# Two attentions with routed experts: another table of places for the side work

**Trace summary.** The page is one execution under the profiler, slowest core; times in us unless marked ns, Lnnn a source line. Parts: engine busy times, 40 slices in busy tenths (PEclk is TensorE's granted clock), DMA queues, the critical chain, the costliest instruction groups (busy, mean ns, idle before and its releaser), DMA issues.

```text
span 1666.3 us, 32299 instructions
## 1 busy us (share of the span) xinstructions
PE 1229.4 (74%) x8800; PEld 699.5 (42%) x8913; DVE 1150.1 (69%) x3236; ACT 781.9 (47%) x1814; POOL 502.9 (30%) x465
## 2 busy tenths in 40 slices
PE   2588888889887199942467778787878788629993
PEld 1244444445443199941122323232323222219993
DVE  5676786787773566634778788878888788256764
ACT  0155555455555044412256666566666566504441
POOL 3210322322222245532423233424341401224551
PEclk9899999999998599965679999889999999959996
DMA  3321202202200278811220202121211210027885
GB/s 120 106 116 61 89 25 74 92 22 73 92 15 15 90 205 243 247 56 59 65 75 23 80 28 87 43 71 33 81 51 51 62 40 15 14 90 213 244 250 157
DMA packets 114820, 148.79 MB, mean 89 GB/s; under 512 B 17256, under 2 KB 84080, under 8 KB 114525
## 3 DMA queue, kind: packets, MB, share of 16 engines
q1 hardware_dynamic: 85256, 82.75, 15.8%
q10 hardware_dynamic: 20736, 47.49, 10.6%
q0 software_dynamic: 8704, 17.06, 2.9%
HBM read 99.69 MB, written 48.07 MB: 89 GB/s over the span
## 4 chain that ended last, share of the span: by engine, by line
PE 50%; DVE 20%; issue 11%; ACT 9%; DMA 4%; SPq 2%; ACTq 1%; POOL 1%; DVEq 0%; another core or an unknown queue 0%; POOLq 0%
PE ps L1583 8%; PE ps L1422 8%; PE ps L1596 8%; PE ps L1406 7%; PE ps L1388 6%; DVE negmax L1208 5%; ACT shared L698 4%; DMA stacks<-maxparts 2%; PE ps L1448 2%; PE ps L1509 2%; PE ps L1391 1%; SPq L473 1%; PE ps L1409 1%; DVE xn L889 1%; ACT oT L706 1%
## 5 line engine op out<-in xcount | busy, mean ns | idle before, releaser
L1208 DVE TENSOR_REDUCE negmax<-ps 128x1 f32<-128x512 f32 (+3 forms) x864 | 551.1, 662 | 208.7 <-PE ps L1391 113.8
L698 ACT ACTIVATE shared<-ps 128x512 f32<-128x512 f32 (+3 forms) x1024 | 500.7, 519 | 407.7 <-PE ps L1409 211.6
L1388 PE MATMUL ps<-stacks 128*128 128x512 bf16 (+3 forms) x969 | 322.6, 360 | 108.2 <-DVE negmax L1208 67.6
L1406 PE MATMUL ps<-stacks 128*128 128x512 bf16 (+3 forms) x967 | 335.6, 359 | 90.2 <-ACT shared L698 61.4
L1422 PE MATMUL ps<-shared,vones 128*16 128x512 f32 (+3 forms) x2048 | 241.7, 545 | 5.1 <-ACT oT L706 1.6
L1388 PEld LDWEIGHTS ps<-stacks 128*128 128x128 bf16 x1024 | 103.0, 101 | 305.0 <-DVE negmax L1208 204.0
L1406 PEld LDWEIGHTS ps<-stacks 128*128 128x128 bf16 x1024 | 101.5, 100 | 263.1 <-ACT shared L698 198.6
L609 POOL DMA_INDIRECT expert_lists<-rec_out,slots x128 | 126.6, 989 | 243.4 <-DVE rec_out L1174 208.4
L669 POOL DMA_INDIRECT expert_rows<-shared,row_ids x144 | 141.1, 980 | 177.0 <-DVE shared L1330 153.5
L1583 PE MATMUL ps<-shared 128*128 128x128 f32 x1152 | 158.0, 282 | 14.3 <-ACT shared L810 14.3
L815 ACT ACTIVATE shared<-ps,shared 128x128 f32<-128x128 f32 x288 | 89.9, 363 | 164.9 <-PE ps L1583 148.1
(11 more groups left out here) (190 smaller groups left out, 1479.5 us busy)
## 6 DMA issues: line engine op xcount, KB each, us to landing
shared<-in_wstream ACTq DMA_DIRECT2D x144, 322.0 KB
part_blocks<-parts SPq DMA_DIRECT2D x96, 144.0 KB
stacks<-part_blocks SPq DMA_DIRECT2D x64, 216.0 KB
part_blocks<-parts SPq DMA_DIRECT2D x96, 128.0 KB
stacks<-part_blocks SPq DMA_DIRECT2D x64, 192.0 KB
shared<-expert_lists SPq DMA_DIRECT2D x144, 66.0 KB
ystage<-expert_rows SPq DMA_DIRECT2D x16, 256.0 KB, 5.3
shared<-expert_rows SPq DMA_DIRECT2D x16, 256.0 KB
```

The source lines that it names most:

```text
L698: nc.scalar.activation(probs[:, quad % 4, h, 0:w], ps[:, SBANKS + i % EBANKS, 0:w], ACT.Exp, scale=SCALE).then_inc(s["exp_done"], 1)
L1208: nc.vector.tensor_reduce(negmax[:, half, :].rearrange("p (g t q) -> p g t q", g=2, q=NT)[:, g, h0:h0 + nh, q], ps[:, i % SBANKS, 0:nh * w ...
L1388: mm = nc.tensor.matmul(ps[:, i % SBANKS, o:o + w], qstacks[odd][:, first_tile(g) + h, q * P:(q + 1) * P], kstacks[odd][:, first_head(g) + ...
L1406: mm = nc.tensor.matmul(st[:, 0:S - q0], kstacks[odd][:, first_head(g) + h, kt * P:(kt + 1) * P], qstacks[odd][:, first_tile(g) + h, q0:S] ...
```

**Old kernel.**

- median of 3 runs: 1667.45 us (1666.82 to 1670.15)
- the profiled execution: 1668.29 us, its span 1666.3 us
- mean granted TensorE clock: 0.891
- TensorE busy: 1229.4 us (74%)
- VectorE busy: 1150.1 us (69%)
- ScalarE busy: 781.9 us (47%)
- GpSimd busy: 502.9 us (30%)
- chain that ended last: TensorE 50%, VectorE 20%, issue 11%, ScalarE 9%, DMA 4%

**Computes.**

```python
x = x + attn_a(layernorm(x))   # 16 heads of 8, rope, causal softmax, no bias
x = x + ffn(layernorm(x))      # softmax over 8 experts, top 2, relu MLP 128-512-128, gates renormalised
x = x + attn_b(layernorm(x))   # hyperbolic, not causal, see below
x = x + ffn(layernorm(x))

def attn_b(h):
    h_tan = log_map0(h, curv)                      # arcsinh(nc)/nc * h
    q_tan, k_tan, v_tan = heads(h_tan @ W.T + bias)
    q_hyp, k_hyp = exp_map0(q_tan), exp_map0(k_tan)  # sinh(nc)/nc * v, per head
    q_time = sqrt(1 / curv + sum(q_hyp**2)); k_time = sqrt(1 / curv + sum(k_hyp**2))
    logits = -(q_hyp @ k_hyp.T - q_time * k_time.T) / sqrt(8)
    return merge(softmax(logits) @ v_tan) @ wo_w.T + wo_b
```

**Patch.** The diff puts new numbers into the table of places. In the first attention the projections stand sooner (the fourth at 1.04 for 1.28), the norm of batch b + 3 ends at 0.34 for 1.50, and the logits stand at 1.40 for 1.34. In the second attention the output projection, second norm, routing and ranks stand sooner (ranks at 1.36 for 1.70), and so does the log map (its logarithm at 1.32 for 1.56). SyncE writes the second part ahead of the maxima rows of the next half, and loads expert rows ahead of the stacks. GpSimd takes the first attention's norm power first in a batch.

```diff
--- before.py
+++ after.py
@@ -84,15 +84,15 @@
 
 SCORES_END = 0.86
 PLACE = {
-    "a": {"oT0": 0.20, "oT1": 0.31, "oT2": 0.42, "oT3": 0.53, "onormT": 0.66, "oproj": 0.78, "rstd2": 1.02,
-          "norm2T": 1.20, "rec": 1.22, "logits": 1.34, "rexp": 1.62, "rank": 1.76,
-          "vproj": 0.24, "normT": 0.38, "proj0": 0.60, "proj1": 0.88, "proj2": 1.12, "proj3": 1.28, "rstd": 1.50,
+    "a": {"oT0": 0.20, "oT1": 0.30, "oT2": 0.40, "oT3": 0.51, "onormT": 0.64, "oproj": 0.77, "rstd2": 0.96,
+          "norm2T": 1.09, "rec": 1.11, "logits": 1.40, "rexp": 1.62, "rank": 1.78,
+          "vproj": 0.24, "normT": 0.36, "rstd": 0.34, "proj0": 0.52, "proj1": 0.70, "proj2": 0.90, "proj3": 1.04,
           "vcopy1": 0.16, "vcopy0": 1.16},
-    "b": {"oT0": 0.20, "oT1": 0.31, "oT2": 0.42, "oT3": 0.53, "onormT": 0.66, "oproj": 0.78, "rstd2": 1.02,
-          "norm2T": 1.17, "rec": 1.19, "logits": 1.30, "rexp": 1.56, "rank": 1.70,
-          "vproj": 0.23, "normT": 0.33, "proj0": 0.42, "proj1": 0.52,
-          "square": 0.60, "root": 0.74, "sinh": 0.92, "hypT0": 1.12, "hypT1": 1.24, "hypT2": 1.36, "hypT3": 1.48,
-          "rows": 0.98, "rstd": 1.20, "nc": 1.40, "ln": 1.56,
+    "b": {"oT0": 0.18, "oT1": 0.27, "oT2": 0.36, "oT3": 0.45, "onormT": 0.54, "oproj": 0.63, "rstd2": 0.84,
+          "norm2T": 0.93, "rec": 0.95, "logits": 1.02, "rexp": 1.24, "rank": 1.36,
+          "vproj": 0.23, "normT": 0.31, "proj0": 0.40, "proj1": 0.50,
+          "square": 0.58, "root": 0.70, "sinh": 0.88, "hypT0": 1.08, "hypT1": 1.20, "hypT2": 1.32, "hypT3": 1.44,
+          "rows": 0.94, "rstd": 1.07, "nc": 1.20, "ln": 1.32,
           "vcopy1": 0.16, "vcopy0": 1.16}}
 ACT_FIRST = ("rec", "rexp", "ln", "square", "root", "sinh", "vcopy0", "vcopy1")
 LAG = {"pe": 0.0, "act": 0.015, "dve": 0.03}
@@ -474,18 +474,18 @@
                         "j t (q n) -> j (t q) n", n=P), maxparts[:, half, j, :]).then_inc(s["maxrows"][half], 16)
 
             def batch(ph, b, odd, prev, following):
+                if following >= 3 and ph == "b":
+                    load_rows(b + 3, False)
                 if following >= 1:
                     for half in range(2):
                         stack(ph, b + 1, 1 - odd, half, not prev)
-                if following >= 3 and ph == "b":
-                    load_rows(b + 3, False)
                 max_rows(ph, b, odd, 1)
                 if following >= 2:
-                    write_parts(ph, b + 2, False, (0,))
+                    write_parts(ph, b + 2, False, (0, 1))
                 if following >= 1:
                     max_rows(ph, b + 1, 1 - odd, 0)
                 if following >= 2:
-                    write_parts(ph, b + 2, False, (1, 2))
+                    write_parts(ph, b + 2, False, (2,))
 
             def attention(ph):
                 if ph == "b":
@@ -617,16 +617,17 @@
 
             def batch(ph, b, odd, prev, following):
 
+                if following >= 3 and ph == "a":
+                    rstd_of(ph, 0, b + 3, "norm_var", "norm_rstd")
                 if following >= 3 and ph == "b":
                     add_expert_rows(b + 3)
                 if following >= 2 and ph == "b":
                     sinh_series(b + 2)
                 if prev:
                     rstd_of(ph, 1, b - 1, "norm2_var", "norm2_rstd")
-                if following >= 3:
+                if following >= 3 and ph == "b":
                     rstd_of(ph, 0, b + 3, "norm_var", "norm_rstd")
-                    if ph == "b":
-                        log_roots(b + 3)
+                    log_roots(b + 3)
                 if following >= 2:
                     split(pool, pool_chain[ph], ph, b + 2, False)
                 if prev:
```

**After the run.** New time over old: 1.0077, so slower.

The changed kernel takes 1680.62 us (median of 6 runs, 1676.42 to 1686.48) where the kernel before takes 1667.78 us (6 runs): the ratio is 1.0077, with a 95% interval of 1.006 to 1.0094. It is slower by 12.8 us. The profiled execution has a span of 1680.5 us and a mean granted clock of 0.899.

What follows compares the result with a forecast made beforehand. Bound: lockstep of TensorE, VectorE and ScalarE, none saturated, with VectorE stretched by GpSimd's split. Per batch 1.9 us plus 4.5 us, in five batches 32 us; two thirds credited, some 21 us, giving 1646 us, between 1624 and 1664.

Steps and rivals of the forecast that it cites:

- The step that failed: Second attention: routing, ranks and log map end near place 1.45, when the split is only about to begin.
- The mechanism itself: Both attentions: GpSimd's split stretches VectorE's SBUF-to-SBUF operations, not maxima; 2.05 and 3.55 us in the chain of waits.
- The term of the first attention: First attention: the 128x32 comparison, 2.06 us inside the split and 0.19 after; about 1.9 us per batch, five batches.
- the credit of two thirds: Both attentions: TensorE and ScalarE also set the pace, so about two thirds of 32 us, some 21 us, is credited.
- the prediction's 4.5 us: Second attention: two tiny routing operations of 1.37 and 3.54 us, each 0.19 outside the split; 4.5 us per batch.
- The way to the other side: Both attentions: late norm power plus packed side work starve TensorE, 3 us a batch, near 1675 us; chance of slower 0.10.
- a norm power behind the scatters: First attention: power first on GpSimd behind eight scatters, wanted by VectorE at 0.37; part of 3 us a batch.
- dense side work between 1.02 and 1.45: Second attention: more side work packed there helps starve TensorE; part of the same 3 us a batch.
- SyncE's earlier part writes and row load are off the path: SyncE: two part writes and earlier row load cost nothing, as stacks are needed half a batch later.

Runs made afterwards that it cites:

- the first attention's part alone: The kernel before with only the first attention's new places (row "a") and its norm power first on GpSimd: 1662.34 us, ratio 0.9951.
- the second's alone: The kernel before with only the second attention's new places (row "b"), SyncE's order as before: 1687.99 us, ratio 1.011.

**Why the prediction was wrong.**

The prediction gave 1646 us, between 1624 and 1664, and faster; the kernel took 1680.62 us, slower by 12.8 us.

The main cause of the measured outcome: in the second attention the last steps of the ranks (the slots of the tokens in their experts' lists) on VectorE were placed so that they fall into GpSimd's split, the three long instructions in which GpSimd makes the second and third part of queries and keys. There each waits for the rest of a GpSimd instruction. In one batch these are 3.63, 1.22 and 4.03 us for casts and an addition of 4 or 8 columns, 8.4 us more than they need, where the kernel before lost 5.6 us in that half to three other small operations. With the ranks alone moved back behind the split (1.76 for 1.36) the kernel took 1639.6 us, 41.0 us less. Its five second halves with routing are 43.0 us shorter together; such waits are 28.7 us less in them, and TensorE's busy time for the same work is about 15 us less, at a higher granted clock.

Against the kernel before, these waits grew by 8.8 us (36.8 for 28.0 in the five halves). The five halves grew by 15.5 us and the first halves of the same batches by 5.2 us, so a part of the loss is not in the waits themselves, and what makes it up was not tested.

The step that failed was that in the second attention routing, ranks and the log map end near place 1.45, when the split is only about to begin (places run from 0 to 2 over the two halves of a batch). Routing and log map did; the ranks did not. The split begins when ScalarE has made the last copy of the hyperbolic parts, whose place is 1.44, and the pieces behind the ranks' place of 1.36 are taken one or two behind each maximum, so that they run on through three maxima to beyond it. In the trace ScalarE's last copy ended at 1054.06 us, the split began at 1054.30 us and VectorE reached the first of the casts 0.45 us later, at 1054.75. In batch 5, which has no norm and no log map, VectorE was a little ahead: only one cast was caught (3.43 us), and its half is 39.8 us long where the four before it have 46.7 to 48.5. The prediction should have counted the pieces against the maxima up to the split; and since each piece that is caught costs as much as one that is freed gains, it should have given that miss the price of the whole gain.

The mechanism itself was right in the main: casts, scalar and two-input operations from SBUF to SBUF on VectorE that meet the split stop for it, maxima do not, and such a stop is on the path. It was told too widely, as a reduction from SBUF to SBUF took its usual 0.15 us inside GpSimd's cast (at 1062.74 us in the kernel before). The batch without routing shows the gain that was meant: before, the log map's last three steps took 1.27, 1.53 and 3.62 us in the split, about 6.0 us too long; after, they lie ahead of it and that half is 5.9 us shorter (39.53 to 33.67). The Trainium skill draws the same line in SBUF — State Buffer, section "Who interferes with whom": VectorE's copies, casts and scalar operations in their two-port modes, and any VectorE instruction with two SBUF inputs against a GpSimd instruction that reads SBUF, compete for one port pair, "Issue order, not op shape, decides who blocks", and a reduction doesn't compete on this chip. The traces agree: the cast that began 0.45 us after GpSimd's subtraction ended at 1058.38 us beside GpSimd's 1058.36, and reductions inside the split took 0.15 to 0.18 us.

The term of the first attention was too small. The prediction took 1.9 us a batch there, one stretched comparison, and credited two thirds. Without the norm wait a batch took 29.9 + 26.0 = 55.9 us where it was 28.2 + 31.3 = 59.5: 3.6 us, nearly twice that. More than one operation had been stretched. In the kernel before, behind the comparison of 2.06 us (0.19 us outside the split), the split also held these:

```profile
175.60 0.68 DVE L1103 TENSOR_TENSOR rt<-rt,const 128x32 f32<-128x32 f32 x1
...
176.89 2.39 DVE L889 TENSOR_SCALAR xn<-x,moments,rstd 128x128 f32 x4
```

The first takes 0.19 us outside the split, and the four of the second row take 1.11 us in the kernel after. That makes 1.87 + 0.49 + 1.28 = 3.6 us, all of which was gained. So the credit of two thirds was too small too: here, and in the half without routing, what the waits cost came back whole (3.6 for 3.6 us, and 5.9 for 6.0). In the second attention the prediction's 4.5 us left out a third operation of 1.16 us; the kernel before lost 5.6 us a batch there.

The way to the other side was named with two mechanisms, 3 us a batch together, and 1675 us. The first, a norm power behind the scatters, is real: VectorE waited 4.99 and 4.82 us in two batches for it, and with the norm's end alone moved from 0.34 to 0.70 the kernel took 1669.19 us, 11.4 us less. The second, that dense side work between 1.02 and 1.45 starves TensorE, is not what cost most of the time, since all of that but the ranks' steps stayed in place in the kernel that took 1639.6 us. That 1675 lies near the 1680.62 us measured is therefore luck: the larger cause is in neither mechanism.

That SyncE's earlier part writes and row load are off the path held as far as it was seen: the first attention's part alone gained 6.6 us, the second's alone lost 19.0 us, and the sum, 12.4 us, leaves 0.4 us for SyncE's order and all else, with an uncertainty of some 8 us. SyncE's order was not run alone.

With both numbers moved (the ranks to 1.76, the norm's end to 0.70), the rest of the table as it is, the kernel took 1630.89 us, 0.9763 of the time of the kernel before. So the change carries a gain larger than was forecast, and two of its places turn it into a loss.

**What to carry to other kernels.**

A short VectorE instruction that began inside a long GpSimd one cost either nothing (maxima, reductions) or the rest of GpSimd's instruction (casts, scalar and two-input operations in SBUF), so take VectorE's SBUF work out of such a stretch as a whole, and check in the trace where its last piece really lands, not where the table puts it. When an operation is moved sooner, ask what its helper engine has still to finish: GpSimd's power was one microsecond of work behind eight scatters and their completion. A stop of some microseconds on TensorE cost more than itself (4.93 us made a half 6.4 us longer), since the half around it then ran in part at the lower clock; and a change made of several moves is best measured part by part, because here -6.6 and +19.0 us lay under one +12.8.

**What the runs showed of the hardware.**

- A cast of 128x4 on VectorE took 3.63 us when it met a GpSimd instruction of 4.06 us, and 0.16 us in the kernel with the later ranks; it ended with GpSimd's instruction to within 0.04 us. A reduction inside the split took 0.15 us, a maximum out of PSUM 0.69 us, as outside it.
- Bringing such waits from 8.4 to 1.6 us in a half of 46.94 us made it 9.7 us shorter, with TensorE's granted clock at 0.98 for 0.89 of full speed. In the first attention the half with a VectorE wait of 4.99 us ran at 0.91 and the same half without it at 1.00, and it was 6.4 us longer.
- The completion of the last of eight indirect scatters was seen 6.47 us after its issue began, although GpSimd needs only about 1.26 us for each.
- In the kernel before, the kernel after and the one with the later norm, batch 3 of the first attention, where the loop goes back to its beginning, starts with a pause of 3.79, 4.25 and 3.96 us for which the profile shows no releaser. No run tested its cause, which stays open.
